# A Mamba block and a mixture of experts on eight cores: C stored by chunk, small operations on GpSimd, a new order of setup, idle products on TensorE

## What was changed

C is stored in DRAM by chunk, so that the load of half a chunk reads one contiguous run for each partition. The loads of the expert weights are split in halves and interleaved with those of C. The carry between chunks, seven small router operations and the shift of the residual input are on GpSimd. The softplus of the first chunk runs in two halves. The order of setup and the step tables are new, and TensorE gets products whose result nobody reads.

```diff
-        c_dram = nc.dram_tensor("c_dram", [NST, T], F32, kind="Internal").ap()
+        c_dram = nc.dram_tensor("c_dram", [NCH, NST, P], F32, kind="Internal").ap()
 ...
 def store_c(g):
     sp.wait_ge(c_copied, g + 1)
-    sp.dma_start(c_dram[:, group(g)], xdc[C_ROW:C_ROW + NST, group(g)]).then_inc(c_stored, 16)
+    chunks = slice(0, 1) if g == 0 else slice(1, NCH)
+    sp.dma_start(c_dram[chunks].rearrange("c n t -> n c t"),
+                 xdc[C_ROW:C_ROW + NST, group(g)].rearrange("n (c t) -> n c t", t=P)).then_inc(c_stored, 16)
 ...
 def load_c(c):
 ...
-        sp.dma_start(cb[:, c % CBUF, ns, :], c_dram[ns, span(c)].partition_broadcast(P)
-                     ).then_inc(c_loaded[c % CBUF], 16)
+        sp.dma_start(cb[:, c % CBUF, ns, :].rearrange("p n t -> p (n t)"),
+                     c_dram[c, ns].rearrange("n t -> (n t)").partition_broadcast(P)).then_inc(c_loaded[c % CBUF], 16)
+load_w1(0)
 store_c(0)
 load_c(0)
 ...                     (wout, router weights, b2)
+load_w1(1)
 store_c(1)
 load_c(1)
-(w1 halves 0 and 1, w2 halves 0 and 1)
-for c in range(CBUF, NCH):
-    load_c(c)
+load_w2(0)
+load_c(2)
+load_w2(1)
+load_c(3)
# GpSimd: new
+def carry(c, pairs):            (was on VectorE)
+    ns = slice(2 * pairs.start, 2 * pairs.stop)
+    pool.wait_ge(a_first_done, NH * c)
+    pool.wait_ge(scan_done, NP * (c - 1) + pairs.stop)
+    pool.tensor_tensor(carried[:, c, ns, :], a_first[:, c, :, ns].rearrange("p h n -> p n h"), hst[:, ns, :, P - 1],
+                       ALU.mult).then_inc(carry_done, 1)
+def top_two(c):                 (add bias, max and max_index stay on VectorE)
+    pool.tensor_scalar(ex, lg, mx[:, c, 0:1], None, ALU.subtract)
+    pool.tensor_copy(ixf, ix)
+    pool.tensor_scalar(m1, iota_f, ixf[:, c, 0:1], None, ALU.is_equal)
+    pool.tensor_scalar(m2, iota_f, ixf[:, c, 1:2], None, ALU.is_equal)
+    pool.tensor_tensor(m1, m1, m2, ALU.add)
+def mask(c):                    pool.tensor_tensor(ex, ex, m1, ALU.mult)
+def weights(c):                 pool.tensor_scalar(wr, ex, sm[:, c:c + 1], None, ALU.mult)
+def shift_input(c):             (nm = mean * 1/dev, then x1 - nm; was on VectorE)
 ...
 residual_input: once for all four chunks -> one chunk at a time, at pair 3 of each chunk
# ScalarE and VectorE: softplus of chunk 0 in two halves, each step for h = 0, then h = 1
+def first_log():
+    for h in range(NH):
+        act.activation(ex_[:, h, :], halves(work)[:, h, :], ACT.Abs).then_inc(first_soft[h], 1)
+    (Exp, Ln, Exp in the same way; then Relu)
+def first_square(): ...         def first_step_size(): ...
# ScalarE, order of the setup after turn(0)
-Amat exp; deviations(1); SILU table; wdt_h; silu_first; turn(1); split_xdbl(0); soft_log(0); late_cols; soft_square(0)
+deviations(1); SILU table; silu_first; wdt_h; split_xdbl(0); first_log; Amat exp; first_square; turn(1); late_cols
# TensorE
-WARM = (6, 4)
+WARM = [3, 5, 2, 6]
+KEEP = {12: 0, 13: 0, 14: 1, ..., 18: 1, 20: 1, 22: 1, 23: 3, 24: 1, 26: 1, 28: 1, 30: 1, 33: 1, 39: 2, 40: 1, 41: 1, ...}
+    (the entries not written are 0)
 def keep_busy(bank, times):
     for _ in range(times):
-        pe.matmul(bank[:, 0:P], ident[:, :], ident[:, :], start=True, stop=True)
+        pe.matmul(bank[:, :], ident[:, :], idle[:, :], start=True, stop=True)      (idle is all zero)
 ...
+        keep_busy(hpsum[1], KEEP.get(STEPS * c + 4 * p + q, 0))
-turn(1); x_dbl(0); ...; time_step(0); spread_first(0); conv_in(0)
+x_dbl(0); warm_up; time_step(0); ...; turn(1); warm_up; spread_first(0); conv_in(0)
 layer1, layer2:
-    if c == 0 and e == 0: pe.wait_ge(w1_loaded, 2 * 16)        (w2_loaded alike)
+    if c == 0 and e % (E // 2) == 0: pe.wait_ge(w1_loaded[e // (E // 2)], 16)
# the step tables AHEAD, BEHIND, LAYER1, HIDDEN, LAYER2, EXPERT, OUTPUT have new values, e.g.
-'act_silu': 4, 'ratio': 22, 'step_size': 25, 'act_decay': 26        (chunk 1)
+'act_silu': 8, 'ratio': 21, 'step_size': 25, 'act_decay': 31
-LAYER1 3: [12, 12, 20, 21, 24, 31, 40, 41]      LAYER2 3: [20, 27, 33, 39, 45, 54, 56, 58]      OUTPUT 3: 57
+LAYER1 3: [8, 12, 21, 21, 32, 40, 51, 55]       LAYER2 3: [22, 26, 32, 43, 46, 60, 63, 67]      OUTPUT 3: 60
```

More of the change, by code:

```diff
@@ L21 @@
 EXP_LN_TABLES, SILU_TABLES = "natural_log_exp_and_others", "silu_and_others"
-WARM = (6, 4)
+WARM = [3, 5, 2, 6]
+KEEP = {12: 0,
+ 13: 0,
+ 14: 1,
+ 15: 0,
+ 16: 0,
+ 17: 0,
+ 18: 1,
+ 19: 0,
+ 20: 1,
+ 21: 0,
+ 22: 1,
+ 23: 3,
+ 24: 1,
+ 25: 0,
+ 26: 1,
+ 27: 0,
+ 28: 1,
+ 29: 0,
+ 30: 1,
+ 31: 0,
+ 32: 0,
+ 33: 1,
+ 34: 0,
+ 35: 0,
+ 36: 0,
+ 37: 0,
+ 38: 0,
+ 39: 2,
+ 40: 1,
+ 41: 1,
+ 42: 0,
+ 43: 0,
+ 44: 0,
+ 45: 0,
+ 46: 0,
+ 47: 0,
+ 48: 0,
+ 49: 0,
+ 50: 0,
+ 51: 0}
 DT_ROW, ONE_ROW, C_ROW, LOW_ROW = 0, 24, 32, 64
 STEPS = 32
-AHEAD = {1: {'act_silu': 4,
+AHEAD = {1: {'act_silu': 8,
      'pe_xdbl': 12,
-     'act_xdbl': 7,
-     'low': 17,
-     'pe_dt': 17,
+     'act_xdbl': 8,
+     'low': 16,
+     'pe_dt': 16,
      'act_soft1': 16,
-     'ratio': 22,
-     'act_soft2': 17,
+     'ratio': 21,
+     'act_soft2': 19,
      'step_size': 25,
[L40 to L46, removed]
+     'act_decay': 31},
+ 2: {'pe_dt': 0, 'act_soft1': 3, 'ratio': 7, 'act_soft2': 4, 'step_size': 10, 'act_decay': 26},
+ 3: {'pe_dt': 0, 'act_soft1': 2, 'ratio': 7, 'act_soft2': 5, 'step_size': 11, 'act_decay': 26}}
+BEHIND = {0: {'pe_sum': 1,
+     'gate': 5,
+     'pe_turn_y': 3,
      'act_turn_y': 3,
-     'pe_out': 4,
+     'pe_out': 5,
      'resid': 6,
@@ L51 @@
      'x1': 7,
-     'act_rs2': 5,
+     'act_rs2': 6,
      'xf': 12,
-     'pe_turn_f': 9,
-     'act_turn_f': 8,
-     'pe_router': 12,
+     'pe_turn_f': 10,
+     'act_turn_f': 11,
+     'pe_router': 11,
      'top_two': 15,
-     'act_route': 12,
+     'pool_top': 12,
+     'act_route': 11,
+     'pool_mask': 13,
      'softmax': 15,
[L60 to L68, removed]
+     'pool_weights': 13,
+     'pool_shift': 18,
+     'pe_wr': 16,
+     'act_wr': 15,
+     'pe_b2': 22,
+     'act_b2': 21},
+ 1: {'pe_sum': 2,
+     'gate': 7,
+     'pe_turn_y': 5,
+     'act_turn_y': 5,
+     'pe_out': 6,
      'resid': 7,
@@ L73 @@
      'xf': 9,
[L74 to L86, removed]
+     'pe_turn_f': 11,
+     'act_turn_f': 8,
+     'pe_router': 11,
+     'top_two': 12,
+     'pool_top': 11,
+     'act_route': 10,
+     'pool_mask': 11,
+     'softmax': 14,
+     'pool_weights': 15,
+     'pool_shift': 17,
+     'pe_wr': 16,
+     'act_wr': 15,
+     'pe_b2': 16,
+     'act_b2': 16},
+ 2: {'pe_sum': 1,
+     'gate': 2,
+     'pe_turn_y': 2,
      'act_turn_y': 1,
-     'pe_out': 3,
+     'pe_out': 5,
      'resid': 6,
      'act_rs1': 3,
-     'x1': 7,
-     'act_rs2': 7,
-     'xf': 9,
+     'x1': 6,
+     'act_rs2': 5,
+     'xf': 7,
      'pe_turn_f': 8,
-     'act_turn_f': 11,
+     'act_turn_f': 9,
      'pe_router': 9,
-     'top_two': 11,
+     'top_two': 10,
+     'pool_top': 9,
      'act_route': 11,
[L99 to L103, removed]
+     'pool_mask': 11,
+     'softmax': 13,
+     'pool_weights': 11,
+     'pool_shift': 15,
+     'pe_wr': 13,
+     'act_wr': 19,
+     'pe_b2': 18,
+     'act_b2': 20},
  3: {'pe_sum': 1,
-     'gate': 5,
-     'pe_turn_y': 2,
+     'gate': 1,
+     'pe_turn_y': 1,
      'act_turn_y': 2,
@@ L112 @@
      'act_rs2': 3,
[L113 to L117, removed]
+     'xf': 6,
+     'pe_turn_f': 6,
+     'act_turn_f': 4,
+     'pe_router': 8,
+     'top_two': 7,
+     'pool_top': 7,
      'act_route': 6,
+     'pool_mask': 7,
      'softmax': 10,
[L120 to L125, removed]
[3 rows of a table removed]
-HIDDEN = {0: [15, 20, 20, 22, 33, 35, 37, 43],
[3 rows of a table removed]
-LAYER2 = {0: [19, 23, 25, 29, 33, 38, 39, 46],
[3 rows of a table removed]
-EXPERT = {0: [22, 28, 28, 36, 36, 40, 43, 46],
[3 rows of a table removed]
-OUTPUT = {0: 52, 1: 52, 2: 48, 3: 57}
+     'pool_weights': 7,
+     'pool_shift': 16,
+     'pe_wr': 13,
+     'act_wr': 7,
+     'pe_b2': 16,
+     'act_b2': 18}}
+LAYER1 = {0: [11, 15, 19, 23, 26, 35, 37, 38],
[3 rows of a table added]
+HIDDEN = {0: [12, 20, 21, 21, 33, 34, 38, 42],
[3 rows of a table added]
+LAYER2 = {0: [20, 25, 27, 28, 35, 39, 39, 46],
[3 rows of a table added]
+EXPERT = {0: [22, 26, 32, 36, 38, 40, 44, 47],
[3 rows of a table added]
+OUTPUT = {0: 51, 1: 54, 2: 54, 3: 60}
 TAIL_STEPS = 72
@@ L164, in mamba_moe_kernel @@
     SPREAD_AHEAD = 2
+    RESIDUAL_AT = 3
     DECAYS_AHEAD = 2
@@ L209, in mamba_moe_kernel @@
         fence = sb("fence", [P, 1])
+        idle = sb("idle", [P, 512])
         xs = sb("xs", [P, NCH, D])
@@ L284, in mamba_moe_kernel @@
         c_copied, xd_ready, dt_filled, abs_done = sem("c_copied"), sem("xd_ready"), sem("dt_filled"), sem("abs_done")
-        relu_dt, lp, soft, poly, du_ready = sem("relu_dt"), sem("lp"), sem("soft"), sem("poly"), sem("du_ready")
+        relu_dt, soft, ratio_done, poly = sem("relu_dt"), sem("soft"), sem("ratio_done"), sem("poly")
+        first_soft = [sem(f"first_soft{h}") for h in range(NH)]
```

(192 more changed lines are left out.)

132 lines of the change are left out of this document (41 added, 91 removed), and 24 rows, old and new, of tables (EXPERT, HIDDEN, LAYER1, LAYER2).

## The computation

```python
def _mamba(xn, ...):                       # D_MODEL 128, D_INNER 256, 16 states, 4 taps
    xi, z = jnp.split(xn @ W_in, 2, axis=-1)
    xc = silu(causal_conv(xi, conv_w) + conv_b)
    dt_lo, Bm, Cm = jnp.split(xc @ W_xp, [8, 24], axis=-1)
    delta = softplus(dt_lo @ W_dt + dt_bias); A = -exp(A_log)
    h[t] = h[t-1] * exp(delta[t] * A) + (delta[t] * xc[t]) * B[t]     # lax.scan over t
    y[t] = sum_n h[t] * C[t]
    return ((y + xc * D_skip) * silu(z)) @ W_out
def _L0_ffn_ref(x, ...):                   # 8 experts, top 2, 128 -> 512 -> 128
    top_vals, top_idx = top_k(x @ W_router + b_router, 2)
    w = softmax over the two, zero elsewhere
    return sum_e w[:, e] * (relu(x @ W1[e] + b1[e]) @ W2[e] + b2[e])
x = x + layernorm(mamba(layernorm'(layernorm(x))) + layernorm(x))
x = x + layernorm(ffn(layernorm(x)))
```

## The kernel as it stood

| what | value |
|---|---|
| time, median of 3 (lowest to highest) | 176.03 us (175.86 to 176.4) |
| profiled execution: its own time, its span | 177.63 us, 175.8 us |
| spans of the eight cores | 167.2 to 175.8 us |
| busy share: TensorE, VectorE, ScalarE, GpSimd | 73%, 62%, 64%, 47% |
| chain that ended last, by engine | PE 28%; DVE 16%; ACT 13%; issue 6%; POOL 4% |
| router steps in that chain | DVE ixf L1042 1%; DVE m L1044 1% |
| idle time of GpSimd before the products L466 | 45.2 us, of which 20.6 us until C has landed |
| products of the last chunk end | 147 us |

### One profiled run, no edit

The page is one execution under the profiler, slowest core; times in us unless marked ns, Lnnn a source line. Parts: engine busy times, 40 slices in busy tenths (PEclk is TensorE's granted clock), DMA queues, the critical chain, the costliest instruction groups (busy, mean ns, idle before and its releaser), DMA issues.

```text
span 175.8 us, 2672 instructions; the slowest of 8 cores (167.2 to 175.8 us)
## 1 busy us (share of the span) xinstructions
PE 127.7 (73%) x798; PEld 111.1 (63%) x798; DVE 109.9 (62%) x283; ACT 112.5 (64%) x368; POOL 83.4 (47%) x108
## 2 busy tenths in 40 slices
PE   5817994056422863779998967999678997899990
PEld 5706572033301753759987856998667796789990
DVE  1591288202825659993778897889889992453323
ACT  2736689306976639536999747696575964467551
POOL 4090300099999239974637854575722794000000
PEclk9999999557655555555999996599999999999998
DMA  3500223400043279976971121000000000000000
GB/s 92 169 0 2 74 54 71 75 0 9 20 65 56 64 206 317 325 181 55 78 89 50 57 79 41 15 0 0 4 0 2 16 1 4 0 0 19 0 0 15
DMA packets 13547, 10.13 MB, mean 58 GB/s; under 512 B 1535, under 2 KB 11358, under 8 KB 13534
## 3 DMA queue, kind: packets, MB, share of 16 engines
q1 hardware_dynamic: 13114, 9.84, 25.0%
q10 hardware_dynamic: 420, 0.14, 0.3%
HBM read 9.68 MB, written 0.29 MB: 57 GB/s over the span
## 4 chain that ended last, share of the span: by engine, by line
PE 28%; DVE 16%; ACT 13%; issue 6%; POOL 4%; POOLq 1%; DVEq 0%
PE opsum L839 7%; PE hpsum L825 6%; ACT aring L551 5%; ACT hb L600 4%; PE ypsum L771 2%; PE vb L825 2%; POOL pring L466 2%; PE ypsum L839 2%; PE vb L744 2%; DVE vb L973 2%; DVE ixf L1042 1%; POOL pring L471 1%; DVE carried L996 1%; ACT rsc L483 1%; DVE m L1044 1%
## 5 line engine op out<-in xcount | busy, mean ns | idle before, releaser
L466 POOL TENSOR_TENSOR pring<-hst,cb 128x512 f32<-128x512 f32 x32 | 40.8, 1274 | 45.2 <-DMA cb<-c_dram 20.6
L986 DVE TENSOR_TENSOR_SCAN hst<-aring,vb 128x512 f32<-128x512 f32 x32 | 38.7, 1211 | 6.8 <-ACT aring L551 6.8
L551 ACT ACTIVATE aring<-delta,Amat 128x127 f32<-128x127 f32 x128 | 41.9, 394 | 1.4 <-DVE delta L962 1.4
L600 ACT ACTIVATE hb<-hpsum,late_cols 128x128 f32<-128x128 f32 x112 | 31.3, 371 | 9.5 <-PE hpsum L825 8.8
L825 PE MATMUL hpsum<-xft,w 128*128 128x128 f32 x224 | 34.1, 305 | 1.5 <-DMA w<-in_L_ffn_W 1.3
L839 PE MATMUL opsum<-w,hb 128*128 128x128 f32 x224 | 32.2, 290 | 3.9 <-DVE acc L1068 3.4
L825 PEld LDWEIGHTS hpsum<-xft,w 128*128 128x128 f32 x224 | 31.3, 218 | 2.2 <-DMA w<-in_L_ffn_W 1.4
L839 PEld LDWEIGHTS opsum<-w,hb 128*128 128x128 f32 x224 | 28.9, 201 | 5.5 <-issue 4.1
L771 PE MATMUL ypsum<-ident,pring 128*128 128x128 f32 x72 | 16.0, 328 | 12.8 <-POOL pring L471 12.0
L744 PE MATMUL vb<-xd,pick 88*128 88x256 f32 x64 | 19.1, 393 | 6.5 <-DVE hst L986 6.4
L973 DVE TENSOR_TENSOR vb<-du,vb 128x512 f32<-128x512 f32 x32 | 21.8, 684 | 1.2 <-PE vb L744 1.2
(11 more groups left out here) (147 smaller groups left out, 187.0 us busy)
## 6 DMA issues: line engine op xcount, KB each, us to landing
cb<-c_dram SPq DMA_DIRECT2D x8, 512.0 KB, 15.9
w<-in_L_ffn_W SPq DMA_DIRECT2D x2, 1024.0 KB, 20.5
conv_raw<-in_L_attn_conv_w SPq DMA_DIRECT2D x1, 512.0 KB, 4.2
out_x<-xo SPq DMA_DIRECT2D x4, 64.0 KB, 1.6
xs<-in_L_attn_x SPq DMA_DIRECT2D x1, 192.0 KB, 4.2
win<-in_L_attn_W_in ACTq DMA_DIRECT2D x1, 128.0 KB, 3.2
wz<-in_L_attn_W_in SPq DMA_DIRECT2D x1, 128.0 KB, 4.0
wout<-in_L_attn_W_out SPq DMA_DIRECT2D x1, 128.0 KB
```

The source lines that it names most:

```text
L466: pool.tensor_tensor(pring[:, i % RP, :, :, :], hst[:, 2 * p:2 * p + 2, :, :], cb[:, c % CBUF, 2 * p:2 * p + 2, :].unsqueeze(2).broadcast_ ...
L551: act.activation(aring[:, i % RA, s, h, 1:P], delta[:, h, c * P + 1:(c + 1) * P], ACT.Exp, scale=Amat[:, h, n:n + 1]).then_inc(exp_done, 1)
L600: act.activation(hb[:, (E * c + e) % HID, f, :], hidden_bank(c, e)[:, f * P:(f + 1) * P], ACT.Relu, bias=late_cols[:, B1C + u:B1C + u + 1] ...
L986: dve.tensor_tensor_scan(hst[:, 2 * p:2 * p + 2, :, :].rearrange("p s h t -> p (s h t)"), aring[:, i % RA, :, :, :].rearrange("p s h t -> ...
```

## A guess before measuring

The whole kernel was taken to stand behind GpSimd products waiting for C. 176.0 - 9.8 (first wait) - 4 (second wait) - 1 (router operations) - 2 (clock, expert weights) = 159 us; predicted 159.5 us, 80% between 151 and 167.

## Measured

Faster: a run takes 10.9% less time than it did.

| | before | after |
|---|---|---|
| time, median of 4 runs (lowest to highest) | 175.94 us (175.44 to 176.4) | 159.56 us (156.27 to 162.98) |
| ratio | 1 | 0.8907 (0.8848 to 0.8965) |
| median span of the cores 0 to 3 in the profiled execution, granted clock | 173.2 us, 0.846 | 154.0 us, 0.978 |
| core 3: first product with C, last product, end | 35.3, 144.5, 174.7 us | 22.7, 124.4, 154.5 us |
| core 3: busy us of VectorE, GpSimd | 110.7, 83.2 | 92.8, 94.8 |

Two of the four runs after took 162.01 and 162.98 us, with some cores at a granted clock near 0.83 instead of 0.98; the ratio rests on the other two, 156.27 and 157.12 us, and the rows after are those of core 3, which kept 0.978. In brackets behind a ratio is its 95% interval. By the ratio the change is worth 176 x (1 - 0.8907) = 19.2 us.

What follows compares the result with a forecast made beforehand.

Steps and rivals of the forecast that it cites:

- the layout of C: Broadcast load of C before the GpSimd products: 9.8 us from the first wait and 4 us from the second.
- all the rest: Router operations taken off VectorE, 1 us net, and TensorE kept fed with expert weights coming sooner, 2 us.
- C's first wait: First GpSimd product with C would begin at 25.4 instead of 35.2 us, removing 9.8 us, all on the path.
- Why the load was slow: Broadcast of C: source runs growing from 512 B to 4 KB would let two halves land in at most 8.4 us.
- The comparison with another load: Convolution weights, 512 KB from one 4 KB run for all partitions, land 4.2 us after issue; C needs 15.9.
- C's second wait: Later wait of GpSimd products for C, about 6 us, would vanish; 4 counted, part being slack of the scans ahead.
- Small operations off VectorE: Small router operations taken off VectorE would gain 1 us net, since GpSimd needs answers and waits of its own.
- Clock and idle products: TensorE, 38 to 93 us, clock 0.56 and 0.69: keeping it fed, and expert weights sooner, would gain 2 us.
- Their price: The 16 idle products on TensorE would cost 17.5 us at the high clock, in what was idle time.
- The way to the other side: Clock stays low during idle products, which cost 35 us; TensorE holds up scans and experts: 178 us; slower given 0.04.
- The tail: The last 29 us of the kernel would keep their length.

## Afterwards

### Why the prediction came close, and which of its steps did not hold

**Outcome and main cause.** 159.5 us were forecast and 159.56 is the median; by the ratio the kernel takes about 156.8 us (176 x 0.8907). The total is close in part by luck: the layout of C was counted at 13.8 us and gave 8.6 by itself, all the rest was counted at 3 and gave 10.7 on top of it. The main cause of the gain is the layout of C in DRAM. With the old store and load put back alone, the kernel takes 170.83 us, 13.2 us more; with the new ones alone in the kernel before, it takes 168.08 us, 8.6 us less. What was slow about the old layout is where the 512 B pieces lie, 2048 B apart, and not their size. The second cause is the small router operations, the carry and the shift of the input that left VectorE: put back alone, they cost 7.9 us.

**C's first wait: right, and nearly in full.** The forecast was that the first product with C would begin at 25.4 instead of 35.2 us and that the 9.8 us lie on the path. With C's layout alone it begins at 25.6 on core 3 (35.3 before), and the last product and the end come 8.2 us sooner.

**Why the load was slow: wrong.** The step was that the source runs grow from 512 B to 4 KB and that the old load was held up by small pieces. A load in pieces of 512 B, 13580 packets in all as before, out of a source that is contiguous for a chunk, lands in 5.8 us, and the kernel takes 157.82 us. What was slow was to read 512 B pieces 2048 B apart: 16.0 us in the kernel before, 17.3 in the kernel after. At 2112 B apart they take 11.0. The comparison with another load that had one 4 KB run and took 4.2 us differed in both the size and the place of its pieces, so it foretold the time and could not name the cause. The change alters both at once, so naming the wrong one cost the forecast nothing; that was luck.

**C's second wait, 4 us: not gained by itself.** The wait did vanish, but with C's layout alone the waits for scans grew by 7.7 us, from 18.4 to 26.1: VectorE set the pace at once, and the layout gave 8.6 us instead of the 13.8 of both terms. In the kernel after, where VectorE has less to do, it is worth 13.2. The step added up terms of which one needs another part of the change. That this part is the relief of VectorE is argued from the waits; no run has the new layout and that relief and nothing else.

**Small operations off VectorE, 1 us: mis-sized.** Together with the carry and the shift of the input, for which no term stood, they are worth 7.9 us in the time and 4.7 us on core 0, whose clock stayed up. The step took one microsecond net, because GpSimd needs answers and waits. The chain before gave little warning: two of the router steps stand in it with 1% each, while the first products still waited for C. But operations of 2 or 8 elements that took up to 1.19 us on VectorE were already held up by GpSimd, and in the chunks that waiting goes when they move.

**Clock and idle products, 2 us together with the expert weights: the clock's part is not found.** Without the 16 idle products in the chunks the clock falls to 0.59 between 38 and 66 us and the kernel takes 157.47 us, the same within 2 us. Their price was about right, 15.1 us of TensorE on core 3 where 17.5 were reckoned, and it fell in idle time as said; what failed is that the clock would pay. The way to the other side, a clock that stays low while the idle products run, did not come: it is 1.00 from 33 to 66 us. The expert weights that come sooner were not tested alone.

**The setup: missed.** No term stood for it, yet the first scan begins at 19.95 instead of 24.60 us on core 3 with the softplus in halves and the new order. The wait for C takes back part: the product begins 2.9 us sooner than with C's layout alone. The store of C for the first chunk, 8 KB, now stands behind a load of expert weights and lands later, most of all on the cores 1, 3, 5 and 7: 3.6 to 4.2 us where it took 1.4. Those four are the ones whose first product still waits for C, and it begins there at 22.3 to 23.2 us and on the others at 20.9 to 21.2. No run moves that load behind the store or undoes the setup alone.

**The tail: right.** It keeps its length, 30.1 us against 30.2 from the last product to the end.

The sum was 16.8 us and 19.2 came. In one order C's layout gives 8.6 us and all the rest 10.7, in the other the rest gives 6.1 (the kernel after with the old layout, ratio 0.9655) and the layout 13.2; 13.8 and 3 were forecast. Each of these has an uncertainty of 1 to 2 us. So the term that was too small is the rest. Of its 10.7 us, 7.9 go when the operations are put back on VectorE, and 2.8, (0.9513 - 0.9354) x 176, stay with everything else: setup, order of the weights, step tables, idle products. What each of those carries was not told apart.

### What to carry to other kernels

When a wait ends, ask which engine is next in line before counting the wait behind it: here C's layout alone took away 20 us of waiting and gained 8.6. A small tensor that many partitions read is worth laying out in DRAM in the order in which it will be read: here that took the load from 16 to 6 us, with pieces of 512 B as with pieces of 4 KB. Small operations on VectorE should be priced by their lengths in the stretch where GpSimd is busy, and before repairing a clock that falls, look whether anything waits for TensorE there: here nothing did.

### What the runs showed of the hardware

**Place of the pieces in DRAM.** The same 512 KB broadcast in 512 B pieces, in the kernel after on core 3: 17.3 us to landing with rows 2048 B apart, 11.0 with 2112 B, 5.8 side by side; the eight cores give 13.8 to 17.3, 7.8 to 11.1 and 4.9 to 6.9. The Trainium skill, in "DMA: Bandwidth & Descriptors", section "Latency and other measured facts", reports DMA copies that lose up to half their rate at row pitches that are large powers of two, and advises padding or a contiguous layout. Its copies have pitches from 512 KiB, where the rate is still nearly whole, to 8 MiB. The traces here agree in direction alone: the loss stands already at 2 KB, by a factor of 17.3 / 5.8 = 3.0, and a padding of 64 B takes away about half of it. Why pieces that lie apart land later was not measured.

**VectorE waits out GpSimd.** The router of chunk 0 in the kernel before, timeline of core 2 from 71 to 76 us:

```profile
71.36 0.72 POOL L443 TENSOR_TENSOR delta<-sp,rl 128x256 f32<-128x256 f32 x1
...
71.42 0.68 DVE L1042 CAST ixf<-ix 128x2 f32<-128x2 uint32 x1
72.14 0.77 DVE L1044 TENSOR_SCALAR m<-iota_f,ixf 128x8 f32<-128x8 f32 x1
72.16 0.73 POOL L446 TENSOR_TENSOR du<-delta,xc 128x256 f32<-128x256 f32 x1
72.84 1.27 POOL L466 TENSOR_TENSOR pring<-hst,cb 128x512 f32<-128x512 f32 x1
72.95 1.19 DVE L1046 SCALAR_TENSOR_TENSOR m<-iota_f,ixf,m 128x8 f32<-128x8 f32 x1
...
74.88 1.26 POOL L466 TENSOR_TENSOR pring<-hst,cb 128x512 f32<-128x512 f32 x1
74.98 0.16 DVE L1055 TENSOR_REDUCE sm<-ex 128x1 f32<-128x8 f32 x1
75.17 0.16 DVE L1057 RECIPROCAL sm<-sm 128x1 f32<-128x1 f32 x1
75.37 0.80 DVE L1059 TENSOR_SCALAR wr<-ex,sm 128x8 f32<-128x8 f32 x1
```

The cast of two elements starts at 71.42 and ends at 72.10, as GpSimd's operation ends at 72.08. The next, 8 elements, ends at 72.91, GpSimd's at 72.89; then 74.14 and 74.11; and the last, 76.17 and 76.14. Each of them ends some 0.03 us after the GpSimd operation that it met. The sum and the reciprocal, in the midst of a GpSimd product, take 0.16 us and are not held. The same cast in the four chunks, shortest, median and longest in ns:

```profile
L1042 DVE CAST ixf<-ix x4: 168/639/1054, 71.4 to 155.4; 128x2 f32<-128x2 uint32 x4
```

In the last chunk GpSimd is idle and the cast takes 168 ns. In chunk 1 it runs from 101.81 to 102.86 us and GpSimd's product ends at 102.83; in chunk 2 from 132.27 to 132.86 and GpSimd's sum ends at 132.85. The Trainium skill, in "SBUF — State Buffer", section "Who interferes with whom", says that VectorE and GpSimd share a pair of ports, which one instruction holds to its end, for VectorE's faster two-port modes and for two inputs in SBUF, while a reduction never takes it. By that rule the trace agrees: the cast, the comparisons and the scaling are held, the sum is not. Scans, with one input in PSUM, keep 1.20 to 1.22 us throughout.
